# First experts and cross attention in one program per engine, in hand-shared memory, with the first two pairs' sums reordered

## What was changed

Both phases now return five functions, and one block runs them one after the other on each engine. Their tensors are cut by hand out of shared ones: the 16 experts' weights lie in `l1_w2`, the attention's small tensors in `arena` and `small_mem`, all PSUM in `banks`. What the border ordered is now ordered by semaphores: GpSimd waits for the stores (`y_out`) before it gathers, TensorE for the last results (`s_yo`). The first pair's two sums and its statistics go tile by tile; the second pair's first sums, second sums and statistics stand at three places of the first pair's half. The deferred groups have hidden buffers of their own, and their additions, their Silu and the load of ScalarE's table for Exp stand at other places. Changes of indentation are left out below.

```diff
-        phase_moe0(nc, a, locals())
...
-        phase_xattn(nc, a, locals())
+            arena = sb(joint, "arena", [P, 3072])
+            small_mem = sb(joint, "small", [P, 1024])
+            banks = pb(joint, "banks", [P, 8, 512])
+            moe0 = phase_moe0(nc, a, locals())
+            xattn = phase_xattn(nc, a, locals())
+            block = joint.enter_context(nc.Block())
+            @block.sync
+            def _(sp):
+                moe0[0](sp)
+                xattn[0](sp)
...
# phase_xattn, sync
             scores_in(0)
-            for old in k["gone_sems"]:
-                sp.sem_clear(old)
...
             values_in(0)
+            sp.wait_ge(q["tp"], 2)
+            for old in k["gone_sems"]:
+                sp.sem_clear(old)
# gpsimd
+            for g in range(2):
+                pool.wait_ge(y_out[g], 16 * (NTL0 // U0 // 2))
             for t in range(NT):
# scalar
             def half(p):
...
                     act.copy(hcT[g][u][:, :, :], A[u][:, :]...).then_inc(q["hcT"], 1)
+                if p == 0:
+                    act.activation(warm[:, :], cst[0:1, C_ONE:C_ONE + 1], ACT.Exp)
...
-            left_silu(0, 0)
-            left_silu(0, 1)
-            left_silu(1, 0)
+            for d in range(DEFER):
+                for i in range(KD):
+                    left_silu(d, i)
             root(0)
             normal(0)
-            left_silu(1, 1)
-            act.activation(warm[:, :], cst[0:1, C_ONE:C_ONE + 1], ACT.Exp)
# tensor
             def half(p):
...
+                    else:
+                        pe.wait_ge(s_da, u + 1)
                     pe.wait_ge(q["xn"], b + 1)
...
+                if p == 1:
+                    pe.wait_ge(w_v, 80)
+                    pe.wait_ge(s_da, 4)
                 piece(p - 1, 0, 0)
...
-            left_hidden(0, 0)
-            left_hidden(0, 1)
-            left_hidden(1, 0)
+            pe.wait_ge(s_yo, N_YO - U0)
+            for d in range(DEFER):
+                for i in range(KD):
+                    left_hidden(d, i)
+            pe.wait_ge(s_yo, N_YO)
             left_rows(0, 0)
             left_rows(0, 1)
-            left_hidden(1, 1)
-            pe.wait_ge(s_da, 2)
# vector: combine becomes first_row and second_row, pair_stats becomes row_stats
             def half(p):
...
                     dve.tensor_reduce(gmn[u][:, :], A[u][0:1, 0:S], AX.X, ALU.min)...
                 if p == 0:
-                    rows_of_next()
-                    left_add(1, 0)
-                    left_add(1, 1)
+                    for u in range(TPP):
+                        first_row(1, u)
                 final_stats(p - 1, 0)
...
                     dve.reciprocal(esum[u][:, 1:2], esum[u][:, 0:1]).then_inc(q["es"], 1)
+                if p == 0:
+                    for u in range(TPP):
+                        second_row(1, u)
...
                 finish(p - 1, 1)
-                if more:
+                if p == 0:
+                    for u in range(TPP):
+                        row_stats(1, u)
+                    variances(1)
+                elif more:
                     spread(p + 1)
                 for u in range(2):
...
+                    if p == 0 and u:
+                        spread(1)
                     dve.wait_ge(q["hq"], b + 1)
                     dve.tensor_tensor(prT[g][u][:, :, :], ...).then_inc(q["pr"], 1)
...
+                if p == 0:
+                    left_add(1, 0)
+                    left_add(1, 1)
...
-            combine(0, (lambda: left_gated(0, 0), lambda: left_gated(0, 1)))
-            dve.wait_ge(q["cb"], TPP)
-            pair_stats(0)
-            variances(0)
-            left_gated(1, 0)
+            left_gated(0, 0)
+            for u in range(TPP):
+                first_row(0, u)
+                second_row(0, u)
+                row_stats(0, u)
+                if u < 2:
+                    left_gated(u, 1 - u)
+            variances(0)
+            spread(0)
             left_add(0, 0)
             left_add(0, 1)
-            spread(0)
+            left_gated(1, 1)
```

More of the change, by code:

```diff
@@ L285, in build, with _ @@
         s_xr = sem("s_xr")
-        phase_xattn(nc, a, locals())
+        with ExitStack() as joint:
+            arena = sb(joint, "arena", [P, 3072])
+            small_mem = sb(joint, "small", [P, 1024])
+            banks = pb(joint, "banks", [P, 8, 512])
+            s_yo = moe0_sem("e_yo_s")
+            y_out = [moe0_sem(f"e_y_out{g}") for g in range(2)]
+            moe0 = phase_moe0(nc, a, locals())
[5 more added lines that the diff above has]
+                xattn[0](sp)
+            @block.gpsimd
+            def _(pool):
+                moe0[1](pool)
+                xattn[1](pool)
+            @block.scalar
+            def _(act):
+                moe0[2](act)
+                xattn[2](act)
+            @block.tensor
+            def _(pe):
+                moe0[3](pe)
+                xattn[3](pe)
+            @block.vector
+            def _(dve):
+                moe0[4](dve)
+                xattn[4](dve)
         moe0_sems.close()
@@ new lines, in phase_moe0 @@
+    left = k["left"]
+    ws1, ws3, ws2, bs13 = (left[n] for n in ("ws1", "ws3", "ws2", "bs13"))
+    bs2 = gmem[:, 0:D]
+    gw, gb, cs, ctx_sb = k["gw"], k["gb"], k["cs"], k["ctx_all"]
+    xT = left["xT"]
+    xT4 = xT[:, :, :].rearrange("p g (k n) -> p g k n", k=KD)
+    zrows = xT[:, :, :].rearrange("p g (q d) -> p g q d", q=4)
+    arena = k["arena"]
+    big = [arena[:, 512 * i:512 * i + 512].rearrange("p (t e) -> p t e", e=NE) for i in range(6)]
+    sr, scb, oh1, oh2, t3, mask = big
+    shared = left["shared"]
@@ new lines, in phase_moe0 @@
+    gsh = [[shared[:, 2 * v + i, :] for i in range(KD)] for v in range(2)]
+    ssh = [shared[:, 4 + i, :] for i in range(KD)]
+    ring = [k["rows"][0], k["rows"][1], shared[:, 0:2, :].rearrange("p a (b d) -> p (a b) d", d=D)]
+    ebuf = left["ebuf"]
+    xinT = [ebuf[:, 1024 * g:1024 * g + 1024].rearrange("p (u k n) -> p u k n", u=U0, k=KD) for g in range(2)]
+    sg = [ebuf[:, 2048 + 512 * g:2560 + 512 * g].rearrange("p (u n) -> p u n", u=U0) for g in range(2)]
+    w13_now = [xT[:, 2 * g:2 * g + 2, :].rearrange("p a n -> p (a n)").rearrange("p (u k n) -> p u k n", u=U0, k=KD) for g in range(2)]
@@ new lines, in phase_moe0 @@
+    gidx = sb(ctx, "e_gidx", [P, NTL0], U32)
+    etile = sb(ctx, "e_etile", [1, NTL0 // U0], I32)
+    E_BITS = NE.bit_length() - 1
+    r = {"totE": mask.rearrange("p t e -> p (t e)").rearrange("p (e t) -> p e t", e=NE), "t3": t3, "mask": mask,
+         "ex": ebuf[:, 0:NE * NT + 1],
+         "ti": sb(ctx, "e_ti", [P, NE], I32)[:, :], "red": small[:, 2, 0:NT],
+         "cmp": small[:, 0, 0:NE], "tile": small[:, 1, 0:1]}
+    for i, n in enumerate(("cnt", "tl", "tend", "delta")):
+        r[n] = small[:, 3 + i, 0:NE]
@@ new lines, in gpsimd @@
+    def gpsimd(pool):
+        pool.iota(place[:, :], pattern=[[P, NT]], base=PLACE0, channel_multiplier=1).then_inc(s_token, 1)
+        for b in range(B):
+            normal(pool, b, 1, s_xnp)
+        for g in range(NF):
+            for i in range(KD):
+                pool.wait_ge(s_si, g * 4 + 2 * i + 2)
+                pool.tensor_tensor(gsh[g % 2][i], gsh[g % 2][i], ssh[i], ALU.mult).then_inc(s_gsh, 1)
+        for v in range(RING):
+            pool.wait_ge(xn_out[v], 16 * len(range(v, NG, RING)))
+        pool.wait_ge(s_gidx, 1)
+        for n in range(NGT):
+            if n >= RING:
+                pool.wait_ge(s_xt, (n - RING + 1) * U0)
+            elif n == 2:
+                pool.wait_ge(s_zp, 2 * NF - 2)
+            for u in range(U0):
+                t = n * U0 + u
+                pool.indirect_dma_start(out=ring[n % RING][:, u, :], out_offset=None, in_=xn_dram,
+                                        in_offset=bass.IndirectOffsetOnAxis(ap=gidx[:, t:t + 1], axis=0)).then_inc(x_in[n % RING], 16)
@@ new lines, in scalar, with marks, root, turned_out @@
+    def scalar(act):
+        def marks(b):
+            u = b % 2
+            if b >= 2:
+                act.wait_ge(s_ex, b - 1)
+            act.activation(away[u], cst[:, C_IOTA:C_IOTA + S], ACT.Abs, scale=-2.0, bias=cs[:, 0, b:b + 1]).then_inc(s_mark, 1)
+            act.wait_ge(s_mark, 3 * b + 1)
+            act.activation(away[u], away[u], ACT.Sign, bias=cs[:, 1, b:b + 1]).then_inc(s_mark, 1)
+            act.wait_ge(s_mark, 3 * b + 2)
+            act.activation(path[u], away[u], ACT.Relu, scale=-1.0).then_inc(s_mark, 1)
+        def root(n):
+            part = slice(TPB * LOTS[n][0], TPB * LOTS[n][1])
+            act.wait_ge(s_var, n + 1)
+            act.activation(lnt[:, 1, part], lnt[:, 0, part], ACT.Sqrt).then_inc(s_root, 1)
+        def turned_out(b):
+            c = b % 2
+            act.wait_ge(s_tp, b + 1)
+            act.copy(xT4[:, b // 2, :, c * 256:(c + 1) * 256],
+                     turned_ps[c][:, :].rearrange("p (k n) -> p k n", k=KD)).then_inc(s_xT, 1)
+        def scores_out(g):
```

(218 more changed lines are left out.)

1591 lines of the change are left out of this document (662 added, 929 removed).

## The computation

```python
x = x + align(ctx, layernorm(x))                 # dynamic time warping
# experts: two of 16 for each token, and a shared pair
h = silu(xf @ We1[e] + be1[e]) * (xf @ We3[e] + be3[e])
y = sum over the two chosen e of weight * (h @ We2[e] + be2[e])
z = silu(xf @ ws1 + bs1) * (xf @ ws3 + bs3) @ ws2 + bs2
x = x + y + z
# cross attention, 16 batches of 256 rows against 77 rows of ctx
hc = layernorm(x)
Sim = (hc @ w1)[:, :, None] + (ctx @ w2)[:, None, :] + einsum(hc * w3, ctx) + b
A = softmax(Sim, axis=2);  hq_hat = A @ ctx
Batt = softmax(max(Sim, axis=2), axis=1);  hc_bar = Batt @ hc
x = x + concat([hc, hq_hat, hc * hq_hat, hc * hc_bar]) @ W_qv + b_qv
x = x + experts_top1(layernorm(x))               # 8 experts of 1024
```

## Where the time went without the edit

| stretch, us | TensorE busy, us | granted TensorE clock |
|---|---|---|
| 495 to 512 | 13.99 of 17 | 0.96 |
| 512 to 516 | 2.98 of 4 | 0.50 |
| 520 to 525 | 5.00 of 5 | 1.00 |
| 535 to 540 | 1.63 of 5 | 0.81 |
| 540 to 545 | 5.00 of 5 | 0.51 |
| 552 to 560 | 5.75 of 8 | 0.50 |
| 560 to 570 | 10.00 of 10 | 0.56 |

### Profiler output for the unedited kernel

The page is one execution under the profiler, slowest core; times in us unless marked ns, Lnnn a source line. Parts: engine busy times, 40 slices in busy tenths (PEclk is TensorE's granted clock), DMA queues, the critical chain, the costliest instruction groups (busy, mean ns, idle before and its releaser), DMA issues. The chain is left out here.

```text
span 1027.7 us, 16995 instructions
## 1 busy us (share of the span) xinstructions
PE 845.1 (82%) x4786; PEld 684.8 (67%) x4786; DVE 641.7 (62%) x1834; ACT 395.0 (38%) x1071; POOL 378.4 (37%) x411
## 2 busy tenths in 40 slices
PE   0775777633789879999887999992699999999995
PEld 0544443322435559999746888882599999999995
DVE  5874888897649976886565788877343433333331
ACT  1431212113763236666433355531234343433431
POOL 7574000000113357776053453203444434343431
PEclk9997555556899999999986999996699999999998
DMA  7004132231254015556452674245311111111100
GB/s 237 13 21 104 28 63 54 50 47 36 82 201 211 1 36 160 172 177 165 116 147 73 216 253 168 63 165 227 83 35 41 38 37 42 33 43 32 43 17 21
DMA packets 62014, 96.39 MB, mean 94 GB/s; under 512 B 18703, under 2 KB 50128, under 8 KB 60458
## 3 DMA queue, kind: packets, MB, share of 16 engines
q1 hardware_dynamic: 37831, 61.61, 18.4%
q0 software_dynamic: 10688, 29.27, 10.1%
q10 hardware_dynamic: 13408, 4.47, 1.9%
HBM read 63.82 MB, written 28.66 MB: 90 GB/s over the span
## 5 line engine op out<-in xcount | busy, mean ns | idle before, releaser
L2125 PEld LDWEIGHTS f_bank<-f_xT,ctx_sb 128*128 128x128 f32 x1248 | 148.1, 195 | 4.1 <-issue 2.1
L2125 PE MATMUL f_bank<-f_xT,ctx_sb 128*128 128x128 f32 x1248 | 148.6, 278 | 1.6 <-ACT f_xT L2061 1.6
L2140 PE MATMUL f_bank<-l_w,ctx_sb 128*128 x624 | 141.0, 379 | 0.0
L2140 PEld LDWEIGHTS f_bank<-l_w,ctx_sb 128*128 128x128 f32 x624 | 115.6, 190 | 14.1
L2228 DVE TENSOR_TENSOR xres<-f_bank,f_b 128x256 f32<-128x256 f32 x39 | 16.6, 425 | 169.0 <-PE f_bank L2140 169.0
L1459 POOL DMA_INDIRECT rows<-ys,slot x64 | 64.6, 1009 | 98.0 <-DVE xres L1682 55.6
L2015 POOL DMA_INDIRECT out<-xres,f_row_out x39 | 39.2, 1005 | 156.2 <-DVE xres L2231 156.2
L2061 ACT ACTIVATE f_xT<-f_bank,f_lgb 128x128 f32<-128x128 f32 x78 | 31.4, 453 | 166.1 <-PE f_bank L2113 166.1
L1128 PEld LDWEIGHTS e_bank<-l_w 128*128 128x128 f32 x640 | 76.4, 196 | 1.0
L1128 PE MATMUL e_bank<-l_w 128*128 128x128 f32 x640 | 76.4, 279 | 0.0
L883 POOL DMA_INDIRECT rows<-xn,e_gidx x56 | 59.5, 1063 | 21.2 <-issue 14.9
(11 more groups left out here) (369 smaller groups left out, 1802.3 us busy)
## 6 DMA issues: line engine op xcount, KB each, us to landing
l_w<-in_l_w SPq DMA_DIRECT2D x13, 1024.0 KB, 10.2
ys<-e_arena SPq DMA_DIRECT2D x20, 512.0 KB, 3.5
xres<-in_x SPq DMA_DIRECT2D x4, 1024.0 KB, 9.5
e_w<-in_w SPq DMA_DIRECT2D x1, 4096.0 KB, 13.7
xr<-xres SPq DMA_DIRECT2D x8, 512.0 KB, 4.0
xn<-rows SPq DMA_DIRECT2D x6, 512.0 KB, 2.9
l_w<-in_l_w SPq DMA_DIRECT2D x1, 3072.0 KB, 9.6
e_w<-in_w SPq DMA_DIRECT2D x1, 2048.0 KB, 17.5
```

The source lines that it names most:

```text
L2125: ins = pe.matmul(bank[4 * u + f // 4][:, (f % 4) * P:(f % 4 + 1) * P], w1_now[:, kb, f * P:(f + 1) * P], xT[u][:, kb, :], start=(kb == 0) ...
L2140: ins = pe.matmul(bank[4 * u + RES][:, 0:D], hT[u][:, f, :], flat2(flat2b(w2[:, f:f + 1, bass.ds(e, 1), :])), start=(f == 0), stop=(f == F ...
```

## Measured

New time over old: 0.9893, so faster.

The changed kernel took 1018.12 us (median of four runs, 1016.24 to 1018.86) against 1030.11 us (four runs, 1029.21 to 1031.47): a ratio of 0.9893 on record (the two medians alone give 0.9884), with a 95% interval of 0.9869 to 0.9917. It is 12.0 us faster; 8.0 us had been forecast, and the time lies inside the stated range. The profiled execution took 1018.86 us, 10.6 less than that of the kernel before.

What follows compares the result with a forecast made beforehand. No engine was taken as the limit where the change acts, but a chain of short steps; the second pair's 9.1 us less 1 us for gathers left 8 us, kept while TensorE limits: 1021.4 us, between 1017.0 and 1025.5.

Steps and rivals of the forecast that it cites:

- The border gives little: Block border before the attention: gathers still wait for the last store, first gather at about 513.0, 0.6 us earlier.
- What the freed wait was to bring: At the border: VectorE's memsets and TensorE's deferred products run while the last store of expert rows lands; no size given.
- The first pair: First pair of batches: normalized rows near 529 instead of 532.92, copies of transposed rows near 531 instead of 538.41.
- The second pair's sums hold up the reciprocals: Second pair's sums, spread over waits, leave four ahead of the reciprocals: near 542 us instead of 553.96.
- The mis-sized term: Second pair's normalized rows near 548.3 instead of 557.40, 9.1 us earlier; less 1 us, 8 us kept.
- The 1 us for the gathers: Third pair's gathers, freed only by the second pair's sums, take about ten us to issue: 1 us lost again.
- The way to a slower kernel: TensorE, waiting for single tiles between deferred products, loses full clock for 20 us, costing 10 us: 1031.5 us; slower 0.06.

## Looking back

### Why the prediction was right, and what it mis-sized

**The main cause is the order of the first two pairs, not the block.** The new orders alone, put into the kernel before with its two blocks, took 1017.29 us, a ratio of 0.9874 (0.9845 to 0.9902); the changed kernel in the same rounds took 1018.95 us, 0.9884 (0.9854 to 0.9913). One block with shared memory and the old orders took 1029.74 us, 1.0007 (0.9981 to 1.0032). In the traces the second pair's transposes start 12.05 us earlier, counted from the last expert result; put back one by one, the second pair's sums gave 4.19 us of that back and the first pair's order 6.82, both together 10.85.

**The border gives little: right.** The prediction put the first gather 0.6 us earlier. It came 0.36 us earlier, counted from the start of the last expert result (4.10 us behind it, 4.46 before), because it waits for the last store in either kernel; a second profile of the changed kernel had it at 4.78, so even that is not sure. With the border put back into the changed kernel the time was 1015.72 us, 0.9868 (0.9827 to 0.9909): 3.44 us of idle VectorE at the border were worth nothing that shows.

**What the freed wait was to bring: right in kind, worthless in time.** VectorE's memsets and TensorE's deferred products do run while the store lands, and the first pair's normalized rows come 20.61 us behind the last result, against 22.93 with the orders alone. But TensorE, done early, then waited 4.17 us. This window of the changed kernel (stretch, length, busy time of PE, PEld, DVE, ACT, POOL, granted clock, DMA share, GB/s) shows what followed:

```profile
535.00:540.00 5.00, 5.00 (x19) 4.47 (x19) 1.66 (x6) 2.84 (x10) 0.00 (x0) 0.50 0.06 20
```

The same window with the orders alone:

```profile
535.00:540.00 5.00, 5.00 (x36) 4.54 (x35) 2.52 (x10) 3.87 (x13) 0.00 (x0) 1.00 0.17 48
```

The first pair's 16 score products took 3.65 us at the lower clock and 1.95 us at the full one, and the reciprocals came 33.89 us behind the last result against 32.27. With TensorE's deferred products alone held back until the stores had landed, its clock was full again (1.95 us for the 16 products). The time was 1016.72 us, 0.9886 (0.9865 to 0.9907), no different by its ratio from the changed kernel's 0.9884 and 0.9893; so the traces show the exchange, and its price is too small for the times. In the traces it is some 2 to 3 us, against the freed wait: the third pair's scores came 68.17 and 68.95 us behind the last result in two profiles of the changed kernel, 65.67 with the orders alone and also with the border put back, and 66.81 with TensorE held back.

**The first pair: right.** With its statistics following each tile, and a deferred Silu and a table load moved out of the way, the first pair's normalized rows were forecast near 529 us and the copies of its transposed rows near 531, the copies seven us earlier. They came at 530.82 and 533.24: 3.15 and 6.2 us earlier when counted from the last result. With the first pair's order alone put back the copies were 6.84 us later than in the changed kernel, behind two table loads of 1.28 us and a Silu of 0.69, and the time was 1026.62 us, 0.9974 (0.9950 to 0.9998).

**The second pair's sums hold up the reciprocals: right.** The reciprocals of the first pair's row sums were forecast near 542 us, once most of the second pair's sums no longer stood ahead of them; they came at 544.10 instead of 553.96. With these sums and statistics alone put back ahead of them in one stretch, the reciprocals were 4.23 us later, the third pair's scores 3.84 us later, and the time was 1023.19 us, 0.9941 (0.9916 to 0.9966).

**The mis-sized term is the last one.** The prediction took the second pair's normalized rows, 9.1 us earlier, as the end of the chain, and took off 1 us for the third pair's gathers: 8 us. The rows gained 7.8 us (40.42 us behind the last result, 48.24 before), or 6.8 by their plain times (550.63, 557.40), as the last result itself came 1.05 us later. But they did not end the chain in the kernel before. There TensorE idled 6.01 us for the reciprocals, its granted clock fell to 0.50, and the 24 products behind them took 3.78 us (8 of them) and 3.41 us (16) instead of 2.00 and 1.84. It came to the second pair's transposes 5.5 us after the first rows had started (562.86 against 557.40). In the changed kernel it waits only 0.61 us there and then 2.85 us for the rows, so the transposes gained 12.05 us, not 7.8. In the second profiles of both kernels the rows gained 7.65 us and the transposes 10.39. The 1 us for the gathers did not come off: the third pair's scores, 11.5 us earlier, wait for TensorE, not for the sums.

**How much of this is chance is not settled.** The kernel before, profiled a second time, has the same wait and the same half clock (3.78 us for the 8 products), but its clock was back soon after 560 us, not 568, and its second pair's scores came 58.51 us behind the last result instead of 62.05. Against that profile the scores of the changed kernel's third pair gained 7.9 us, against the first one 11.5; 7.2 and 10.7 with the second profile of the changed kernel. These two executions took 1024.98 and 1029.47 us. The Trainium skill, "TensorE: Matmul & The Clock Gate", Part 1, says that the number of products run at the low clock varies between runs of the same kernel; these two profiles agree (the 16 products after those 8 took 1.93 us in the one, 3.41 in the other). The medians of the kernel before, 1028.86 to 1030.97 us in three more sets of runs, lie near the profile with the later return, but how often either return of the clock occurs was not counted. Nor do the times tell it, since runs also differ ahead of the change: with the old orders put back into the changed kernel, in part or whole, the last expert result started 3.1 to 3.7 us later in three profiles, where no edit acts.

**The way to a slower kernel** (TensorE losing its full clock for 20 us more of busy work) did not come. The clock does fall in the changed kernel's first pair, to 0.50 from 535 to 540 us, but the longest fall of the kernel before, in the second pair, is shorter: 0.68 from 555 to 560 and 1.00 from 560, against 0.50 from 555 to 565 in the first profile before.

### What to carry to other kernels

Where engines hand work around in a short chain, look for what an engine does in program order just ahead of the step that others wait for. Here eight sums and four statistics stood ahead of the reciprocals, and a Silu with two table loads ahead of the copies, none needed yet. The new orders, with these moved, were the whole gain by time, while the idle 3.4 us at a block's border was worth nothing that shows: the next gather waits for a store anyway. When a wait of TensorE is taken away, count the work behind it at both clocks, because here the wait of 6.01 us also halved the clock of the 24 products that followed it; and when work is moved forward, ask where TensorE will idle instead.

### What the runs showed of the hardware

The granted clock has two levels in these rows, 0.50 (1.2 GHz) and 1.00 (2.4 GHz); windows between them are mixtures. It fell in waits of 4.17 and 6.01 us with TensorE idle: the 8 products of 128x256 behind the longer wait took 3.78 us, and 2.00 us where TensorE had waited only 0.61 us. It came back at times that differ by some 8 us between two profiles of one kernel (soon after 568 and 560 us), which moved the second pair's scores by 3.5 us. So two single profiles cannot price a change of a few us in such a stretch: with both old orders in one block one profile had the third pair's scores 75.55 us behind the last result, 4.1 us ahead of the first profile of the kernel before and 0.6 ahead of the second, and ten runs of it showed no gain. Of that profile's 1029.06 us, 3.5 were lost against the changed kernel before the last result even started (513.68 us, 510.21), behind two GpSimd products that took 16.77 us there and 3.36 in the changed kernel.
